# Sum of squares of the delta rule's output: Gram tiles and their diagonals in place of one-column matmuls

## The edit

ScalarE copies the output (`os`) where it squared it (`osq`). TensorE multiplied each 128x128 block of squares by a column of ones; now it makes, for each of the 16 groups of 32 tokens, the 32x32 Gram matrix of the copied output with itself, in a free quarter of the bank `pG`. VectorE multiplies the 128x128 result by an identity pattern, reduces over 32 columns to 128x4, and goes on with the same operation as before, now from SBUF. Two new waits of TensorE guard `pG`: `out_norm` waits for the taps that read the bank's projection, and `grams` for the multiply.

```diff
--- before.py
+++ after.py
@@ -1050,8 +1050,10 @@
         U = m.sb("da_U", [P, 2, DK])
         S = m.sb("da_S", [P, 2, DK])
         og = m.sb("da_og", [P, L])
-        osq = m.sb("da_osq", [P, L])
+        os = m.sb("da_os", [P, L])
         ca = m.sb("da_ca", [P, 3, TB])
+        ogram = m.sb("da_ogram", [P, TB, Q])
+        so = m.sb("da_so", [P, TB])
 
         pp, pa, pY, pG, pZT, pS, pO = banks[0:2], banks[2], banks[3], banks[4], banks[5], banks[6], banks[7]
         pj = (pp[1], pG, pp[0], pp[0], pp[1])
@@ -1109,8 +1111,9 @@
         s_made = m.sem("da_s_made")
         o_mm = m.sem("da_o_mm")
         og_made = m.sem("da_og_made")
-        osq_made = m.sem("da_osq_made")
+        os_made = m.sem("da_os_made")
         so_mm = m.sem("da_so_mm")
+        so_v = m.sem("da_so_v")
         ca_v = m.sem("da_ca_v")
         ca_s = m.sem("da_ca_s")
         wo_mm = m.sem("da_wo_mm")
@@ -1178,6 +1181,8 @@
 
                 pe.wait_ge(silud[0], n + 1)
                 pe.wait_ge(silud[1], n + 1)
+                if not isinstance(n, int):
+                    pe.wait_ge(so_v, 2 * n - 1)
                 pe.sem_inc(tiles_begun, 1)
                 for i in range(TB):
                     for c in range(4):
@@ -1294,9 +1299,15 @@
                 mmul(pO[:, t], U[:, i % 2, :], AqT[:, q, i, :], start=i == 0, stop=True).then_inc(o_mm, 1)
 
             def out_norm(n):
-                pe.wait_ge(osq_made, n + 1)
+                pe.wait_ge(os_made, n + 1)
+                if not isinstance(n, int):
+                    pe.wait_ge(tapped[1], 3 * n + 6)
+                pe.sem_inc(tiles_begun, 1)
                 for i in range(TB):
-                    mm = mmul(pO[:, i:i + 1], osq[:, i * P:(i + 1) * P], ones[:, :], start=True, stop=True)
+                    for c in range(4):
+                        t = slice(i * P + c * Q, i * P + (c + 1) * Q)
+                        at = (3 * TB + i) * Q
+                        mm = mmul(pG[c * Q:(c + 1) * Q, at:at + Q], os[:, t], os[:, t], start=True, stop=True)
                 mm.then_inc(so_mm, 1)
 
             def out_mm(half, n, b, h):
@@ -1499,7 +1510,12 @@
 
             def norm(n, q):
                 dve.wait_ge(so_mm, n + 1)
-                v.scalar_tensor_tensor(out=ca[:, 0, :], in0=pO[:, 0:TB], scalar=1.0 / DK, in1=st[:, q, 1, :],
+                v.tensor_tensor(ogram[:, :, :].rearrange("p i t -> p (i t)"), pG[:, 3 * TB * Q:4 * TB * Q], eye_all[:, :],
+                                ALU.mult).then_inc(so_v, 1)
+                dve.wait_ge(so_v, 2 * n + 1)
+                v.tensor_reduce(so[:, :], ogram[:, :, :], AX.X, ALU.add).then_inc(so_v, 1)
+                dve.wait_ge(so_v, 2 * n + 2)
+                v.scalar_tensor_tensor(out=ca[:, 0, :], in0=so[:, :], scalar=1.0 / DK, in1=st[:, q, 1, :],
                                        op0=ALU.mult, op1=ALU.add).then_inc(ca_v, 1)
 
             def collect(half, n, b):
@@ -1702,9 +1718,9 @@
                 act.wait_ge(u_mm, 4 * n + i + 1)
                 s_.activation(U[:, i % 2, :], pU, ACT.Identity).then_inc(u_kept, 1)
 
-            def square_out(n):
+            def keep_out(n):
                 act.wait_ge(og_made, n + 1)
-                s_.activation(osq[:, :], pO[:, :], ACT.Square).then_inc(osq_made, 1)
+                s_.activation(os[:, :], pO[:, :], ACT.Identity).then_inc(os_made, 1)
 
             def norm(n):
                 act.wait_ge(ca_v, n + 1)
@@ -1767,7 +1783,7 @@
                     first_tap(2, n1)
 
                     keep_y(4, n)
-                    square_out(n)
+                    keep_out(n)
                     silu(1, n1, q)
                     begin_kQ(n1, q)
                     tanh_gate(n1, q)
```

## The program it belongs to

```python
def rmsnorm(x, w):
    return x * lax.rsqrt(jnp.mean(x * x, -1, keepdims=True) + EPS) * w
...
S = S * jnp.exp(gt)[..., :, None]
u = (vt - jnp.einsum('bhk,bhkv->bhv', kt, S)) * bt[..., None]
S = S + kt[..., None] * u[..., None, :]
ot = jnp.einsum('bhk,bhkv->bhv', qt, S)
...
o = rmsnorm(o, o_norm_w) * jax.nn.sigmoid(go)
o = o.reshape(B, T, H * D) @ Wo
```

## Where the time went without the edit

| what | value |
|---|---|
| median of three runs | 2661.71 us (2648.43 to 2666.66) |
| the profiled execution | 2645.11 us, span 2643.1 us |
| TensorE matmul busy | 2301.5 us (87%) |
| TensorE weight load busy | 1719.4 us (65%) |
| VectorE busy | 1664.2 us (63%) |
| ScalarE busy | 1417.4 us (54%) |
| GpSimd busy | 1168.1 us (44%) |
| mean granted TensorE clock | 0.944 of full speed |

### One profiled run, no edit

The page is one execution under the profiler, slowest core; times in us unless marked ns, Lnnn a source line. Parts: engine busy times, 40 slices in busy tenths (PEclk is TensorE's granted clock), DMA queues, the critical chain, the costliest instruction groups (busy, mean ns, idle before and its releaser), DMA issues. The chain is left out here.

```text
span 2643.1 us, 96669 instructions
## 1 busy us (share of the span) xinstructions
PE 2301.5 (87%) x38362; PEld 1719.4 (65%) x38362; DVE 1664.2 (63%) x4410; ACT 1417.4 (54%) x3266; POOL 1168.1 (44%) x1478
## 2 busy tenths in 40 slices
PE   4969786699999999998999999899989999996696
PEld 2435464577777767777777777677777777775364
DVE  4673355476767667776777677676767766776512
ACT  1142213466656666665666666666656665664312
POOL 0002002455555556655565555555555655562100
PEclk9979898699999999999999999999999999997798
DMA  1054830000000000000000000000000000000100
GB/s 59 0 180 122 262 84 16 12 11 8 11 5 11 5 11 5 11 13 5 11 5 11 5 11 5 11 5 13 11 5 11 5 12 5 11 5 1 49 1 32
DMA packets 23886, 69.73 MB, mean 26 GB/s; under 512 B 6850, under 2 KB 16291, under 8 KB 19491
## 3 DMA queue, kind: packets, MB, share of 16 engines
q1 hardware_dynamic: 22690, 60.89, 7.6%
q0 software_dynamic: 768, 2.62, 0.3%
HBM read 58.78 MB, written 4.72 MB: 24 GB/s over the span
## 5 line engine op out<-in xcount | busy, mean ns | idle before, releaser
L1827 POOL TENSOR_TENSOR da_kqP<-da_kqP,da_dec 128x512 f32<-128x512 f32 x449 | 530.8, 1182 | 653.4 <-PE bank L1217 562.4
L1399 DVE SCALAR_TENSOR_TENSOR da_y<-bank,da_hc,da_y 128x511 f32<-128x511 f32 (+2 forms) x585 | 433.6, 741 | 12.0 <-ACT da_y L1621 5.0
L1172 PE MATMUL bank<-da_xs,da_w 128*128 128x512 f16 x1170 | 329.3, 393 | 0.0
L1448 DVE TENSOR_TENSOR da_AT<-bank,da_mask 128x128 f32<-128x128 f32 x385 | 112.1, 291 | 337.4 <-PE bank L1217 312.7
L1252 PE MATMUL bank<-da_MTs,da_Yf 64*64 64x32 f32 x6144 | 256.2, 222 | 75.5 <-ACT da_Yf L1674 61.1
L1830 POOL TENSOR_TENSOR da_kQ<-da_kQ,da_dec 128x256 f32<-128x256 f32 x449 | 306.5, 683 | 0.0
L1252 PEld LDWEIGHTS bank<-da_MTs,da_Yf 64*64 64x64 f32 x6144 | 221.2, 136 | 105.7 <-issue 95.9
L1674 ACT ACTIVATE da_Yf<-bank 128x128 f32<-128x128 f32 x384 | 107.8, 281 | 252.9 <-PE bank L1239 252.7
L1703 ACT ACTIVATE da_U<-bank 128x128 f32<-128x128 f32 x260 | 72.2, 278 | 293.1 <-PE bank L1279 289.6
L1239 PEld LDWEIGHTS bank<-da_M,da_AT 64*64 64x64 f32 x5120 | 177.7, 136 | 78.7 <-issue 55.6
L1239 PE MATMUL bank<-da_M,da_AT 64*64 64x32 f32 x5120 | 213.2, 224 | 0.0
(11 more groups left out here) (298 smaller groups left out, 4794.0 us busy)
## 6 DMA issues: line engine op xcount, KB each, us to landing
ex_wgu<-in_ex_wgu SPq DMA_DIRECT2D x16, 1408.0 KB
ex_wd<-in_ex_wd SPq DMA_DIRECT2D x16, 704.0 KB
da_w_raw<-in_da_w SPq DMA_DIRECT2D x17, 512.0 KB, 3.4
da_wo_raw<-in_da_wo SPq DMA_DIRECT2D x17, 128.0 KB, 2.2
x<-in_x SPq DMA_DIRECT2D x1, 2048.0 KB, 8.1
ex_tab<-ex_xh SPq DMA_DIRECT2D x1, 2048.0 KB, 10.3
ff_w_raw<-in_ff_w SPq DMA_DIRECT2D x1, 2048.0 KB, 9.3
out_x<-x SPq DMA_DIRECT2D x1, 2048.0 KB, 7.5
```

What stands on the lines that cost most here:

```text
L1172: mm = mmul(out, w[:, pw, r, :], src[:, px, c, b * L:(b + 1) * L], start=i == 0 and (s >= 3 or c == 0), stop=i == 2 and (s >= 3 or c == KC ...
L1399: v.scalar_tensor_tensor(out=y[:, s, k:L], in0=pj[s][:, 0:L - k], scalar=hc[:, s * TAPS + 3 - k:s * TAPS + 4 - k], in1=y[:, s, k:L], op0=A ...
L1827: g.tensor_tensor(r, r, f[:, :, 0].unsqueeze(1).unsqueeze(3).to_broadcast([P, 2, nb, w_]), ALU.mult).then_inc(scaled, 1)
```

## Measured

The edit cost 8.8% of the run time.

The changed kernel took 2892.03 us at the median (2888.93 to 2898.04) against 2660.78 us before (four runs of each), a ratio of 1.088 with a 95% interval of 1.0846 to 1.0913: 231 us slower, where 13 us had been forecast.

What follows compares the result with a forecast made beforehand. TensorE and VectorE alternate on the path to the last triangle level; VectorE's added 0.67 us less 0.47 us of waits leaves some 0.2 us, 13 us over 64 passes: 2662 + 13 = 2675 us, range 2654 to 2697.

Steps and rivals of the forecast that it cites:

- VectorE's work: Ahead of the norm in each delta-rule pass: multiply 0.29 us, reduction 0.28 us, two hand-overs of about 0.05 us; 0.67 us together.
- The rest of the pass: Untouched operations of each delta-rule pass: the prediction named no change in their order and gave no size for one.
- The sum: Path to the last triangle level: 0.67 us less 0.47 us of waits leaves some 0.2 us a pass, 13 us over 64.
- TensorE's side: Gram tiles 0.48 us for 1.05 us of one-column matmuls, 0.57 us less a pass, spent waiting; Gram-bank waits should be free.

## Looking back

### Why the prediction was wrong

**The main cause.** The change put the sum of squares, the first input of a 128x4 VectorE operation, into SBUF, where its second input already lay. GpSimd runs a 2.41 us multiply on SBUF at that time of every pass, and the operation didn't end until GpSimd's did: 2.08 us at the median in place of 0.16 us. With those four columns put back into PSUM, and all else of the change kept, the kernel took 2721.33 us (1.027 of the kernel before) where it took 2892.03 us (1.088). The other way round, the old kernel with a copy of its sums to SBUF, and nothing else of the change, took 2923.41 us against 2652.49 us. So 160 to 171 of the 231 us come from where these four columns lie.

**VectorE's work: 0.67 us a pass for the two added operations and their hand-overs, and nothing for the operation behind them.** This step failed, in its second half. The multiply and the reduction took 0.28 and 0.29 us, as priced from like shapes. The operation behind them was given no change in cost, though the memory of one operand had changed, and that was the costly part: 1.8 us on average in place of 0.16 us. The Trainium skill, page SBUF — State Buffer, sections "Who interferes with whom" and "Summary: rules for kernel authors", states the rule: a VectorE instruction with two SBUF inputs contends with a GpSimd instruction that reads SBUF, and the second to issue waits for the first to finish. The traces agree: held to the end of the GpSimd operation (1510.22 and 1510.21 us) where GpSimd began first; not held with one input in PSUM, 0.16 us while GpSimd ran; and not held, 0.16 us, where another operation with two SBUF inputs (the product with beta, in the kernel with the four columns put back) began 0.02 us ahead of GpSimd.

**The rest of the pass: taken to keep its order in time.** This was assumed without being said, and failed too. A product of 128x4 elements with beta, which the diff doesn't touch, has both inputs in SBUF. Before the change it lasted 0.164 us on average and was ahead of GpSimd's next multiply (by 0.17 us in the pass read); after it 1.060 us. In the pass shown TensorE, now waiting, began to load the weights of its last triangle level 0.11 us after VectorE's transpose, where it had been 0.33 us; GpSimd's multiply waits for the matmuls behind that level, and so began 0.04 us ahead of the product. ScalarE then waited 1.55 us for the product. With the sum back in PSUM, putting an input of this product there as well took the kernel from 2721.33 to 2703.87 us.

**The sum: some 0.2 us a pass on the path, so 13 us in all.** The prediction let VectorE's delay pass to the end one for one. It left out that a TensorE that waits can lose its clock. In the pass shown TensorE was busy for 5.48 of 8 us and then had a granted clock of 0.53, near 1.2 GHz, for 7 us, in which three projection matmuls took 1.49 us in place of 0.81 us; over the stage the clock was 0.87 where it had been 0.97. Eleven useless matmuls a pass in those waits brought it back to 0.97 and the kernel from 2892.03 to 2806.59 us, with VectorE held up as before. The Trainium skill, page TensorE: Matmul & The Clock Gate, section "Part 1: The HAM clock gate (the "warmup" mystery)", states that the array's clock follows how busy it has been, between 1.2 and 2.4 GHz; these runs agree.

**What is left with nothing held up.** With the sum and the product's input both in PSUM, the change costs 1.7% (2703.87 us against 2652.49 us), not the 0.5% forecast. The direction was right; the term of 13 us was too small by a factor of more than three. The two VectorE operations alone, on the old matmuls, took 2686.12 us against 2651.92 us, but the product with beta was held up in part of the passes, which I estimate at 19 of these 34 us (0.30 us in each of 64 passes); then some 15 us are the VectorE work itself, near the forecast. TensorE's longer stream, 32 matmul records a pass where there were 8, was priced at nothing. It stops inside the Gram tiles for up to 2.09 us, at fixed places of the loop, 22.7 us in 1800 us with no wait that the profile shows, where it was 2.0 us at the old matmuls. Six useless matmuls a pass took the kernel to 2665.49 us; the clock rose from 0.95 to 0.98, and that idle time fell to 7.0 us. How the remainder splits between stream, clock and VectorE work stays open.

**TensorE's side: 0.57 us a pass gained, the new waits on the Gram bank free.** Apart from the stops, the matmuls took 0.46 us where the old ones took 1.05 us. No wait of TensorE ahead of the Gram tiles or of the next pass's Gram matmuls is put down to VectorE in the trace. Both statements held and were worth nothing here, since TensorE had only more time to wait.

### What to carry to other kernels

When a change moves an input of a VectorE operation from PSUM to SBUF, count the operation's SBUF inputs and look at what GpSimd runs beside it: with two, a small operation can last as long as GpSimd's, and leaving one operand in PSUM avoids it. List the untouched operations with two SBUF inputs as well, with their distance to GpSimd's next start, because a small shift can set them behind it: here 0.2 us did. Where TensorE is the busy engine, price a new wait of it with the clock too: read the granted clock around like waits before adding up microseconds.

### What the runs showed of the hardware

- A VectorE operation of 128x4 elements with both inputs in SBUF lasted until a running GpSimd operation on SBUF ended: 0.16 us became 2.08 to 2.42 us. With one input in PSUM it took 0.16 us beside the same GpSimd operation. The reduction, with one SBUF input, took 0.29 us beside it.
- Useless matmuls made a kernel faster, twice: by 81 to 85 us, with the granted clock up from 0.87 to 0.97, and by 31 to 38 us, with the clock up from 0.95 to 0.98.
- TensorE's stream stopped in the midst of a group of equal matmuls, for 0.5 to 2.1 us, with no wait that the profile shows, at fixed places of each turn of the loop (eight passes). The cause is open.
